# Eleven granules of a kernel's last matrix product, as pairs of 64-row matmuls on two row tiles of TensorE

### What does this kernel compute?

```python
shifts = jnp.arange(PACK_FACTOR, dtype=jnp.int32) * WBITS
wq = qweight[:, None, :] >> shifts[None, :, None] & MASK
wq = wq.reshape(IN_FEATURES, OUT_FEATURES)          # 2048 x 2048
zq = _unpack4(qzeros, OUT_FEATURES) + 1
W = scales[g_idx] * (wq - zq[g_idx]).astype(scales.dtype)
return jnp.einsum('bsi,io->bso', x, W) + bias
...
x = x + _L0_ffn_ref(_layernorm(x, axis=-1), L0_ffn_qweight, L0_ffn_qzeros, L0_ffn_scales, L0_ffn_bias)
```

### What was edited?

Granules 3 to 13 go through a new function, `f_halves`. Each matmul over 128 rows becomes two over 64 rows: rows 0 to 63 of weights and activations are one row tile of the array (`a` = 0), rows 64 to 127 the other (`a` = 1). The two are issued in turn, and at each step the second tile works on the bank four further on, so on the other batch block. A granule then has 48 matmuls and weight loads. Since both tiles add into every bank, at each second step a tile waits until the other tile's pair of two steps before is through; each pair raises one of two semaphores that TensorE itself waits on. From granule 8 on, VectorE's wait for a free slot is on these two semaphores.

```diff
+        half_done = [sem(f"half_done{a}") for a in range(2)]
...
         def slot_free(engine, w):
 
-            if w >= RING:
+            if w >= W_F + 3 + RING + 1:
+                for a in range(2):
+                    engine.wait_ge(half_done[a], 12 * (w - RING - W_F - 3))
+            elif w >= RING:
                 engine.wait_ge(w_used, USED.index(before_in_slot(w)) + 1)
...
+            def f_halves(j):
+
+
+                pe.wait_ge(f_hi_set, j + 1)
+                for part in range(3):
+                    if part == 2:
+                        pe.wait_ge(f_lo_set, j + 1)
+                    left, right = ((hd_hi, hi_slots), (hd_lo, hi_slots), (hd_hi, lo_slots))[part]
+                    for s in range(B * NCH):
+                        for a in range(2):
+                            rows = slice(a * P // 2, (a + 1) * P // 2)
+                            b, n = divmod((s + 4 * a) % (B * NCH), NCH)
+                            at_pair = 4 * (3 * (j - 3) + part) + s // 2
+                            if s % 2 == 0 and at_pair >= 2:
+                                pe.wait_ge(half_done[1 - a], at_pair - 1)
+                            ins = mm(bank[:, 4 * b + n, :], left[rows, j, b * P:(b + 1) * P],
+                                     right[slot_of(W_F + j)][rows, n * CH:(n + 1) * CH], start=False, stop=False)
+                            if s % 2 == 1:
+                                ins.then_inc(half_done[a], 1)
...
             for j in range(3, KT - 2):
-                f_granule(j, 0)
-                f_granule(j, 1)
+                f_halves(j)
```

### What did one profiled run look like?

The page is one execution under the profiler, slowest core; times in us unless marked ns, Lnnn a source line. Parts: engine busy times, 40 slices in busy tenths (PEclk is TensorE's granted clock), DMA queues, the critical chain, the costliest instruction groups (busy, mean ns, idle before and its releaser), DMA issues.

```text
span 406.1 us, 5679 instructions
## 1 busy us (share of the span) xinstructions
PE 356.5 (88%) x2321; PEld 264.6 (65%) x2326; DVE 324.6 (80%) x318; ACT 217.9 (54%) x307; POOL 29.7 (7%) x69
## 2 busy tenths in 40 slices
PE   0166777889799788999999999999999999999996
PEld 0112231326687566787877878888888888888884
DVE  1688889887873479795988986897988999999924
ACT  1788988997430196454855852535626833333100
POOL 6000000008570000000002000000000000000000
PEclk9998986999999899999999999999999999999999
DMA  8999999998083466568365940957100030000006
GB/s 336 420 432 436 422 428 429 421 397 316 0 302 125 137 166 153 180 187 228 133 208 197 220 147 7 387 178 285 77 2 1 2 103 0 2 0 0 2 0 207
DMA packets 23878, 77.90 MB, mean 192 GB/s; under 512 B 2762, under 2 KB 3322, under 8 KB 20730
## 3 DMA queue, kind: packets, MB, share of 16 engines
q1 hardware_dynamic: 21924, 77.01, 52.5%
q10 hardware_dynamic: 1928, 0.53, 0.6%
HBM read 74.91 MB, written 2.10 MB: 190 GB/s over the span
## 4 chain that ended last, share of the span: by engine, by line
PE 66%; DMA 13%; DVE 8%; ACT 6%; ACTq 4%; issue 3%
PE bank L1186 21%; PE bank L1048 12%; DMA raw<-in_ctx 11%; PE bank L1049 11%; PE bank L1050 11%; ACT q L464 4%; PE bank L1061 2%; ACTq L555 2%; PE bank L1150 2%; PE bank L1130 2%; DMA prm_row<-in_L_xattn_x_zp 1%; PE bank L1041 1%; PE bank L1071 1%; ACTq L549 1%; DVE stats L627 1%
## 5 line engine op out<-in xcount | busy, mean ns | idle before, releaser
L488 ACT ACTIVATE w_hi<-raw 128x2048 fp32r<-128x2048 f32 x29 | 55.4, 1912 | 65.5 <-DMA raw<-in_L_attn_Wo 23.6
L657 DVE TENSOR_TENSOR w_lo<-raw,w_hi 128x2048 fp32r<-128x2048 f32 x27 | 62.5, 2319 | 25.0 <-ACT w_hi L488 25.0
L1186 PE MATMUL bank<-w_hi,hd 128*128 128x512 f32 x208 | 53.2, 391 | 0.1
L1009 PE MATMUL bank<-q,at 128*128 128x512 bf16 x123 | 38.0, 436 | 15.7 <-DVE q L713 14.4
L1186 PEld LDWEIGHTS bank<-w_hi,hd 128*128 128x128 f32 x208 | 38.8, 188 | 8.5 <-issue 0.5
L713 DVE TENSOR_SCALAR q<-q 128x2048 bf16<-128x2048 uint8 x32 | 38.4, 1218 | 4.7 <-PE bank L1016 3.4
L1048 PE MATMUL bank<-w_hi,hd 128*128 128x512 f32 x104 | 40.7, 391 | 0.0
L1049 PE MATMUL bank<-w_lo,hd 128*128 128x512 f32 x104 | 40.5, 389 | 0.0
L1050 PE MATMUL bank<-w_hi,hd 128*128 128x512 f32 x104 | 40.5, 389 | 0.0
L1048 PE MATMUL bank<-w_hi,xt 128*128 128x512 f32 x96 | 39.6, 412 | 0.0
L1050 PE MATMUL bank<-w_hi,xt 128*128 128x512 f32 x96 | 38.1, 397 | 0.0
(11 more groups left out here) (158 smaller groups left out, 613.6 us busy)
## 6 DMA issues: line engine op xcount, KB each, us to landing
raw<-in_ctx SPq DMA_DIRECT2D x8, 2048.0 KB, 15.3
raw<-in_L_attn_Wq SPq DMA_DIRECT2D x16, 1024.0 KB, 6.0
ctx_more<-in_ctx SPq DMA_DIRECT2D x7, 2048.0 KB, 16.1
raw<-in_L_attn_Wo SPq DMA_DIRECT2D x13, 1024.0 KB, 5.5
raw_fifth<-in_L_attn_Wo SPq DMA_DIRECT2D x3, 1024.0 KB, 5.1
resid<-in_x SPq DMA_DIRECT2D x2, 1024.0 KB, 12.7
ctx_more<-in_ctx SPq DMA_DIRECT2D x2, 1024.0 KB, 15.2
scale<-in_L_ffn_scales SPq DMA_DIRECT2D x16, 128.0 KB, 6.8
```

Of the source, the lines that this page charges most:

```text
L488: nc.scalar.activation(hi_slots[s], raw_slots[s], ACT.Copy).then_inc(w_hi_set, 1)
L657: nc.vector.tensor_tensor(lo_slots[s], raw_slots[s], hi_slots[s].bitcast(F32), ALU.subtract).then_inc(w_lo_set, 1)
L1009: mm(bank[:, 4 * b + n, :], at[:, k, b * P:(b + 1) * P], q16[:, i % 2, n * CH:(n + 1) * CH], start=start, stop=False)
L1186: return mm(bank[:, 4 * b + n, :], left[:, j, b * P:(b + 1) * P], right[slot_of(W_F + j)][:, n * CH:(n + 1) * CH], start=part == 0 and j = ...
```

### What were the times without the change?

| what | value |
|---|---|
| median of 3 runs | 408.75 us (408.09 to 408.8) |
| the profiled execution's own time / its span in the profile | 407.94 us / 406.1 us |
| TensorE busy over the span | 356.5 us (88%) |
| share of L1186 (matmuls of the last product) in the chain that ended last | 21% |
| L1186 matmuls on `w_hi`, mean length of a record | 391 ns |
| VectorE, one upper multiplication of a granule (L913, `work`) | 2292 ns |
| VectorE, one lower multiplication of a granule (L918, `work`) | 2292 ns |
| VectorE, shift and mask for two granules (L906, `work`) | 1226 ns |
| granted TensorE clock, every window from 270 us on | 1.00 of full speed |
| VectorE busy, 360 to 370 us / 380 to 390 us | 10.00 us / 7.19 us |

### Did it help?

Slower: a run takes 0.55% more time than it did.

The changed kernel takes 411.04 us (median of 7 runs, 410.67 to 412.45), the kernel before beside it 409.17 us. The ratio is 1.0055 with a 95% interval of 1.0036 to 1.0074: about 2.2 us slower.

What follows compares the result with a forecast made beforehand. TensorE alone was taken to set the end; hiding about two thirds of the 3.7 us of matmul gaps gains 2.4 us, with little for tile shape and waits mostly hidden, giving 406.3 us, between 403.8 and 416 us.

Steps and rivals of the forecast that it cites:

- the gap between matmuls would be hidden: TensorE, granules 3 to 13: of 14 ns gap per 227 ns matmul, 3.7 us in all, two thirds hidden, gaining 2.4 us.
- the waits would mostly be hidden: Waits between row tiles: a pair in between lasts 0.45 us, a record ends only 0.16 us after the next start.
- The rival that the prediction named: 132 pairs expose their waits or tiles overlap incompletely: 60 ns each adds 8 us, giving 416.7 us; slower overall 0.32.
- the change of tile shape at both ends costs little: Where TensorE switches to half-row tiles and back: little was taken for it, with no number.
- VectorE would not bind, and issue neither: Per granule VectorE needs 5.2 us against TensorE's 5.44; issue allows far more than the wanted one matmul per 114 ns.

### Why was the prediction wrong?

**The main cause.** The change hides nothing of the gap between matmuls, so it gains nothing, and the time grew by 2.2 us, mainly because the two row tiles wait for each other with a slack of three steps, which is just too little. (A step is one matmul of each tile; slack is the number of steps from the matmul that raises a semaphore to the matmul whose weight load waits for it.) With one step more of slack, and with a wait at every step in place of every second, the 11 granules took 60.06 us in place of 62.08. With a wait at every step but three steps of slack again they took 61.59 us: this pair of runs differs in the slack alone. When each tile kept to one batch block for half a granule, waits as frequent as in the change, but with five steps of slack everywhere except at the change of blocks, took no longer than with all waits except those at the change of blocks left out (60.43 us both).

The starts in the trace show how close it is. With a wait at every step and three steps of slack, a waiting weight load begins 487 ns (median) after the start of the matmul that raises its semaphore: that matmul's record of 392 ns, and some 95 ns more. A weight load that isn't held begins 3 ns after the matmul ahead of it, which with three steps of slack is 2 x 226.7 + 3 = 456 ns after the raising matmul's start, and with four steps 683 ns. So with three steps it comes some 30 ns too late, and with four it has nearly 200 ns in hand. With the late weight loads a step takes 233 ns on average in place of 227, and the two tiles start out of step.

**That the gap between matmuls would be hidden (the step that failed).** The prediction said that 14 of the 227 ns of a matmul are a gap, and took 2.4 us as the gain from two row tiles that hide two thirds of each other's gap. The 227 ns stay, and nothing of the gap is hidden: with the second tile and all waits left out, one tile alone starts a matmul every 227 ns (11 granules in 60.06 us), two tiles in step (a wait at every step, four steps of slack) start a pair every 227 ns (60.06 us), and whole matmuls before took 59.87 us. Each tile keeps its own 227 ns, and the other's stream doesn't shorten them. The rows that the term was read from, scores on four row tiles 29 ns apart, show that tiles overlap and that issue is fast enough, and both held; they don't show what a tile's own next matmul waits for. The size of this term is 0 us. Rows of the trace before pointed that way: bf16 matmuls of 512 columns start 216 ns apart there (at a granted clock of 1.00), on weight loads of 105 ns, where the float32r ones take 227 ns and have weight loads of 188 ns (count | busy us, mean ns | idle us before):

```profile
L1009 PEld LDWEIGHTS bank<-q,at 128*128 128x128 bf16 x128 | 11.0, 105 | 33.8 <-DVE q L713 17.6 <-issue 10.6
L1186 PEld LDWEIGHTS bank<-w_hi,hd 128*128 128x128 f32 x208 | 38.8, 188 | 8.5 <-issue 0.5
```

So the longer gap goes with the float32r operands, and one could expect it to come along with them to each tile. That the weight load makes it is argued, not shown; no run took it by itself.

**That the waits would mostly be hidden (failed too).** The prediction set the pair of steps between the raise and the wait, 0.45 us, against a record that ends 0.16 us after the next start, and so saw time to spare. That leaves out that the wait holds the weight load, which wants to begin almost a whole step ahead of its matmul, and that the held load begins some 95 ns after the record's end. The term measures 2.02 us over 132 pairs of steps, 15 ns each; 1.53 us of it returned when the slack alone was changed. The rival that the prediction named, exposed waits at 60 ns a pair, was the right mechanism at four times its size.

**That the change of tile shape at both ends costs little.** It was given no number. From the last matmul of the correction to the first half are 320 ns, where 229 passed before; from the last half to the first whole matmul 323 ns against 226; and the whole matmuls after it then take 0.15 us longer to the last additions (9.19 against 9.04 us). The second step of the loop starts 337 ns after the first, 0.11 us more than a step. Together 0.45 us. The Trainium skill, "TensorEngine Tiling (Array Packing)", section "Key Properties", says that changing the tiling mode drains TensorE; the trace agrees, at about 0.1 us a time.

**That VectorE would not bind, and issue neither (right).** VectorE's lead at granule 13 grew from 7.4 to 9.4 us, and with a wait at every step and four steps of slack 48 waits, raises and matmuls per granule went through at 227 ns a step.

The sum as the runs have it: 0 for the gap, 2.0 us for the slack and 0.45 us for the shape, nearly 2.5 us, against 2.2 us measured (1.5 to 3.0 by the interval).

### What carries over to other kernels?

Splitting a full 128-row matmul into two halves on two row tiles did the same columns in the same time here: in step, 48 halves took 5.44 us where 24 whole ones did, so for these float32r matmuls, which already fill the array, there was nothing to win in it. Where two tiles do have to take turns on banks, give the wait all the slack that the hazard allows: a wait at each step that names the step which used the bank, four steps back, was free here, a rarer one that has to name a later step, three back, cost 2 us in 60. When a trace shows one kind of matmul with uneven lengths where its neighbours have one single value, look for loads that are held a few tens of ns.

### What did the runs show of the hardware that was not expected?

- Number and price of waits went opposite ways: the two-tile loop took 60.06 us with 48 waits and 48 raises in a granule and four steps of slack, and 62.08 us with 24 of each and three steps.
- The records of two tiles can start against the order of the program. In the change, at 122 of the 132 places where both matmuls of a step raise their semaphores, the record of the second tile's, issued later, is the one that starts first. The raises still land in program order at all 132, the first tile's 34 ns ahead of the second's. The Trainium skill, "TensorE: Matmul & The Clock Gate", section "The mechanism" (of packing small matmuls), says that matmuls start and end in program order; the order of the raises agrees, and so do the starts where the tiles are in step (3 ns apart, the first tile first), but the starts in the change differ.
- Two raises that come due together land 34 to 35 ns apart, in every run with two tiles. In the change and in the run with a wait at every step and three steps of slack, the first tile's weight load waits for the second, later raise and begins 42 to 43 ns (median) after it; the second tile's follows 3 ns behind. Whole matmuls with the same two semaphores have one raise at a time, 14 ns after the end of a record of 389 ns. Half of their waits have three steps of slack too, and most of these weight loads still begin 3 ns after the matmul ahead, 457 ns after the raising matmul's start. The times add up so: 389 + 14 + 42 = 445 ns is early enough for that, and 34 ns more is not. That the second raise tips it is an estimate from these numbers; no run moved a raise.
- A weight load that waits for a second semaphore beside the other tile's began late, although VectorE, which raises the second, was microseconds ahead. With whole matmuls that carry the waits of the change there are 21 such loads, and the wait for the other tile's semaphore is an instruction of its own of 51 ns in the trace, ahead of the load. They begin 55 ns after the matmul ahead, and the loop is 0.3 us longer; in the kernel before, where all that the loads at these places wait for is long done, they begin 3 ns after it.
